# One eviction per product from neighbouring PSUM banks, W sums on VectorE, low parts a product later, and the second sweep in reverse order of pairs

## The chip, the core and the metric

The kernel runs on one NeuronCore of a Trainium2 chip. The metric is the time of one execution on the device, in microseconds, and of several runs the median.

## The reference, cut to what matters

Rows `x` (2 x 1024 x 2048, so 16 tiles of 128 rows), context `ctx` (2 x 2048 x 2048) and a weight `W_up` (2048 x 2048), all float32:

```python
x = x + tanh(g_xattn[0]) * matmul(fake_quant(layernorm(x)), fake_quant(ctx))
y = layernorm(x)
logits = y @ gate_w.T + expert_bias            # 4 experts
one_hot = one_hot(argmax(logits), 4)
base_out = y @ W_up.T
z = einsum('nh,erh->ner', y, lora_A)           # rank 8
delta = einsum('neh,ne->nh', einsum('ner,ehr->neh', z, lora_B), one_hot)
x = x + tanh(g_ffn[0]) * (base_out + delta)
```

## The kernel before, in words

**First stage.** The quantized attention product of all 16 row tiles, in bf16, with transposes on TensorE. Its results `h` go to DRAM (`h_t`). It ends at 263.7 us in the profile. VectorE adds the chunks to the rows (`epi`), ScalarE quantizes, and in the last periods the first W groups are made beside it.

**Product stage.** `y @ W_up.T` with float32-like accuracy: every operand is split into a high and a low float16 part, and three matmuls stand for one. Rows are taken in pairs of tiles, and two tiles by two column halves by two halves of the inner dimension are multiplied by a seven-product scheme (Strassen's form): `PIECES = 7` pieces of the rows, seven pieces of W. The W columns come in two groups `g` (0 and 1) of 512 columns of each half; in group 0 four of the seven products also carry the 36 columns of the gate and of LoRA's A (`EX_J`). The inner dimension is cut into two sweeps: products of pairs 0 to 7 with the first half of the inner dimension (`u` = 0 to 7), then with the second (`u` = 8 to 15). `SEQ` is the order of the (u, g) blocks: (0,0), (1,0), (0,1), (1,1), then u = 2 to 15 with g = 0 and 1. Each block has seven products, so there are 224, numbered `gs` ("product n" below). Pair 0's rows are tiles 12 and 13, pair 1's are 14 and 15.

A product (`product`, L1579) is twice 12 matmuls: `c` = 0 and 1, each into a PSUM bank of its own. A bank is kept over several products: product j = 2 adds to what j = 0 left, 4 to 2, 6 to 4, 5 to 1; so it waits until the earlier one has been taken out (`s_rd`). VectorE takes each half out by one `scalar_tensor_tensor` that adds the scaled bank to the rows (`product_out`, L1228, eviction at L1261), and the 36 side columns by a small instruction before it (`ext_part`, L1220).

**What feeds a product.** ScalarE normalizes the second operand's rows (`pair_norm`, L781), rounds a piece to its high part (`piece_high`, L797); VectorE subtracts to get the low part and makes the sums for later pieces (`piece_low`, L1064); SP issues a transposing DMA (`piece_transpose`, L507) into one of the homes from which TensorE loads it. Four buffers `HB` hold pieces until they are transposed. ScalarE also takes the statistics of the pairs 2 to 7 (`pair_sums`, `pair_squares`).

**W groups.** `w` = 0 to 15: eight for the first sweep's half, eight (w = 8 to 15) for the second's. Those of the second sweep are loaded twice while the first sweep runs: once for the sum of absolute values, from which the scale is made (`abs_sum`, then `group_max` and `power` on VectorE and a GpSimd all-reduce), and once for making the pieces. A W group is made in four steps `i`: ScalarE writes the high part (`w_high`, L740), VectorE the low part (`w_low`, L1129), and three subtractions in the raw buffer stand between them. For w < 4 VectorE makes these (`w_combine`, L1135), for w >= 4 GpSimd (`combine`, L619). For w >= 8 the pieces go through two buffers `BO` to DRAM (`park`, L627, issued on GpSimd's queue); around the change of sweeps SP fetches all fourteen back into the places of the first sweep's pieces (`w_fetch`, L543).

**Rows.** After the first sweep's products of a pair its rows (the half sums) are stored to DRAM (`rows_out`, L818, on ScalarE's queue) and loaded again for the second sweep (`rows`, L519, on SP). Three row buffers (`RB`, L186) go round by u modulo 3. In the second sweep each pair also gets the low-rank part: after the last product of g = 0 VectorE finds the expert and the z values (`route`, L1155), TensorE transposes them and makes eight matmuls, and VectorE adds them to the rows (`delta`, L1274).

**Order.** Every engine's program is one list in order, written out by hand. In the product stage each engine loops over `gs`, and functions say at which `gs` something stands: `piece_at` (pieces), `made_at` (W steps), `stats_at`, `norm_at`, `SUM_AT`, `rows_at`, `store_at`. VectorE at `gs` first takes out product `gs - 1`, then does what is listed for `gs`:

```python
for gs in range(LAST):
    if gs:
        product_out(gs - 1)
    ...
    q = piece_at(gs)
    if q is not None:
        piece_low(q)
    for w, i in made_at(gs):
        w_low(w, i)
```

So whatever VectorE waits for in such a step holds up the next eviction.

## Time and profile before

| what | value |
|---|---|
| median of 2 runs | 1042.5 us (1041.58 to 1043.42) |
| profiled execution | 1048.57 us, span 1046.8 us |
| TensorE matmuls busy | 899.7 us, 86% of the span |
| VectorE busy | 675.1 us, 64% |
| ScalarE busy | 402.9 us, 38% |
| GpSimd busy | 101.9 us, 10% |
| moved by DMA | 231.95 MB, mean 222 GB/s |
| mean granted TensorE clock | 0.943 |

Shares over the whole span mix two stages with different limits, and a matmul counts as busy while it waits in the pipeline. So the stretches of the product stage are read one by one below: what TensorE needs for a product, how long the stretch took, and who released TensorE after each idle time. The granted clock stands beside each stretch: 1.00 is the full 2.4 GHz, and half of it is the other level.

### The profile page before, as it was taken

What the parts mean: (1) busy time and instruction counts of PE and PEld (TensorE: products, weight loads), DVE (VectorE), ACT (ScalarE), POOL (GpSimd) and SP (SyncE); (2) the same over time, 40 slices, a digit from 0 to 9 for tenths busy, and PEclk for the clock granted to TensorE, in tenths of its full rate; (3) what the DMA queues carried; (4) which work ended last, traced back from release to release, by engine and by line L of the source; (5) the groups of instructions that cost most, each with busy time, mean ns of one, the idle gap of its engine ahead of it and who ended that gap; (6) DMA issues with size and microseconds to landing.
All of it is one profiled execution on the core that took longest, in us unless ns stands there. A gap on an engine that the chain in (4) does not pass through costs nothing. (4 is left out here: it accounts for less than half of the span.)

```text
span 1046.8 us, 17682 instructions
## 1 busy us (share of the span) xinstructions
PE 899.7 (86%) x6694; PEld 660.7 (63%) x6718; DVE 675.1 (64%) x1453; ACT 402.9 (38%) x544; POOL 101.9 (10%) x114
## 2 busy tenths in 40 slices
PE   3999999999288978677869789886899999999997
PEld 1444444444266856566757668665788788787785
DVE  6776557786875534455747665643776866867856
ACT  5975774543345445636353721301111121111100
POOL 0000001000331000022222212100000000000000
PEclk9999999999789988888989989898999999999999
DMA  9999983558635587567679589999765675675332
GB/s 361 420 382 404 357 332 127 197 169 284 181 51 172 180 228 232 144 226 186 215 201 285 176 292 252 349 323 359 182 162 162 164 214 157 142 228 136 51 101 81
DMA packets 157734, 231.95 MB, mean 222 GB/s; under 512 B 126176, under 2 KB 127472, under 8 KB 137456
## 3 DMA queue, kind: packets, MB, share of 16 engines
q1 hardware_dynamic: 144592, 154.04, 51.5%
q0 software_dynamic: 8016, 43.19, 10.8%
q10 hardware_dynamic: 5040, 33.56, 7.9%
q8 instruction: 56, 0.92, 0.4%
q14 instruction: 30, 0.25, 0.1%
HBM read 134.90 MB, written 65.45 MB: 191 GB/s over the span
## 5 line engine op out<-in xcount | busy, mean ns | idle before, releaser
L1612 PE MATMUL bank<-arena,rows_T 128*128 128x256 f16 (+2 forms) x4128 | 492.3, 281 | 78.4 <-DVE rows L1261 69.1
L1612 PEld LDWEIGHTS bank<-arena,rows_T 128*128 128x128 f16 x4128 | 409.3, 100 | 156.5 <-issue 85.1
L1261 DVE SCALAR_TENSOR_TENSOR rows<-bank,out_scale,rows 128x256 f32<-128x256 f32 (+2 forms) x388 | 187.0, 482 | 78.3 <-PE bank L1612 62.2
L1500 PE MATMUL bank<-arena,rows_T 128*128 128x512 bf16 x1000 | 222.0, 380 | 3.7 <-DVE arena L1102 2.3
L1612 PE MATMUL bank<-arena 128*128 128x256 f16 (+2 forms) x1248 | 160.7, 292 | 33.3 <-DVE rows L1261 33.2
L1500 PEld LDWEIGHTS bank<-arena,rows_T 128*128 128x128 bf16 x1024 | 99.8, 98 | 121.2 <-issue 4.7
L1612 PEld LDWEIGHTS bank<-arena 128*128 128x128 f16 x1248 | 128.5, 104 | 62.3 <-issue 32.2
L1132 DVE SCALAR_TENSOR_TENSOR arena<-raw,wscale,arena 128x1096 f16<-128x1096 f32 (+1 forms) x64 | 74.0, 1177 | 82.4 <-ACT arena L758 82.4
L758 ACT ACTIVATE arena<-raw,wscale 128x1096 f16<-128x1096 f32 (+1 forms) x64 | 65.8, 1056 | 144.4 <-POOL raw L625 54.7
L809 ACT ACTIVATE halves<-raw 128x512 f16<-128x512 f32 x98 | 59.5, 621 | 139.1 <-DVE raw L1075 79.7
L1066 DVE TENSOR_TENSOR halves<-raw,halves 128x512 f16<-128x512 f32 x98 | 73.6, 751 | 41.0 <-ACT halves L809 40.7
L625 POOL TENSOR_TENSOR raw<-raw 128x512 f32<-128x512 f32 (+2 forms) x36 | 60.3, 1675 | 97.9 <-DVE arena L1132 88.2
L794 ACT ACTIVATE raw<-raw,y_bias,y_scale 128x1024 f32<-128x1024 f32 x18 | 21.4, 1231 | 117.1 <-DVE rows L1261 88.6
L1092 DVE SCALAR_TENSOR_TENSOR rows<-bank,derived,rows 128x512 f32<-128x512 f32 x60 | 44.8, 746 | 24.4 <-PE bank L1500 23.9
L727 ACT ACTIVATE arena<-arena,scal,derived 128x2048 int16<-128x2048 f32 x22 | 45.0, 2084 | 1.6 <-DMA arena<-in_ctx 1.6
L1283 DVE SCALAR_TENSOR_TENSOR rows<-bank,z_back_scale,rows 128x512 f32<-128x512 f32 x52 | 39.0, 751 | 9.4 <-DVE rows L1261 6.0
L990 DVE BATCH_NORM_STATS2 bn<-rows 128x6 f32<-128x512 f32 x60 | 37.3, 681 | 5.0 <-DMA rows<-in_x 4.8
L1261 DVE SCALAR_TENSOR_TENSOR raw<-bank,out_scale,raw 128x256 f32<-128x256 f32 (+2 forms) x60 | 28.9, 482 | 17.7 <-PE bank L1612 15.7
L738 ACT ACTIVATE raw<-raw 128x2048 f32<-128x2048 f32 (+1 forms) x12 | 23.1, 1924 | 42.8 <-DMA raw<-in_w 42.8
L697 ACT ACTIVATE halves<-rows,ln 128x2048 int16<-128x2048 f32 x15 | 31.4, 2091 | 16.0 <-DVE ln L1016 16.0
L1102 DVE TENSOR_SCALAR arena<-arena,derived 128x2048 bf16<-128x2048 int16 x32 | 23.9, 748 | 14.0 <-ACT arena L727 13.7
L816 ACT ACTIVATE arena<-bank 96x256 f16<-96x256 f16 x8 | 3.0, 379 | 69.5 <-PE bank L1565 69.5
(142 smaller groups left out, 491.4 us busy)
## 6 DMA issues: line engine op xcount, KB each, us to landing
arena<-in_ctx SPq DMA_DIRECT2D x22, 1024.0 KB, 16.3
raw<-in_w SPq DMA_DIRECT2D x16, 1024.0 KB, 6.4
h_scratch<-rows POOLq DMA_DIRECT2D x15, 1024.0 KB, 8.2
half_sums<-rows ACTq DMA_DIRECT2D x14, 1024.0 KB, 7.9
rows<-half_sums SPq DMA_DIRECT2D x13, 1024.0 KB, 7.4
raw<-in_w SPq DMA_DIRECT2D x12, 1060.0 KB, 5.6
out<-rows ACTq DMA_DIRECT2D x12, 1024.0 KB, 6.2
raw<-in_ctx SPq DMA_DIRECT2D x10, 1024.0 KB, 9.7
```

What stands on the lines that cost most here:

```text
L625: nc.gpsimd.tensor_tensor(dst, a, b, ALU.subtract).then_inc(s_wq, 1)
L727: A(Qc(c, True), buf, ACT.Relu, bias=z2, scale=V["rs2"]).then_inc(s_cr, 1)
L758: A(made(w, i, 0), blocks(w, i), ACT.Identity, scale=wa[:, w // 4:w // 4 + 1]).then_inc(s_hi, 1)
L809: A(HB(q)[:, 0:C0], piece_source(q), ACT.Identity).then_inc(s_ph, 1)
L990: v.bn_stats(bn[:, u % 2, i, :], Xc(u, i * 512, (i + 1) * 512)).then_inc(s_bn, 1)
L1066: v.tensor_tensor(HB(q)[:, C0:2 * C0], piece_source(q), HB(q)[:, 0:C0], ALU.subtract).then_inc(s_pl, 1)
L1092: v.scalar_tensor_tensor(out=xs, in0=bank[ROT[g % 6]][:, :], scalar=V["coef"], in1=xs, op0=ALU.mult, op1=ALU.add).then_inc(s_epi, 1)
L1132: v.scalar_tensor_tensor(out=made(w, i, 1), in0=blocks(w, i), scalar=wa[:, g:g + 1], in1=made(w, i, 0), op0=ALU.mult, op1=ALU.subtract).th ...
L1261: v.scalar_tensor_tensor(out=xs, in0=src[:, 0:b - a], scalar=gs_[:, 2 * (u // PAIRS) + g:2 * (u // PAIRS) + g + 1], in1=xs, op0=ALU.mult, ...
L1283: v.scalar_tensor_tensor(out=xs, in0=bank[LB[i % 2]][:, :], scalar=gl[:, u - PAIRS, t:t + 1], in1=xs, op0=ALU.mult, op1=ALU.add).then_inc( ...
L1500: mm = mmul(bk, q1T[:, t % 4, kt, :], Q(b, n, kt), start=(kt == 0), stop=(kt == KT - 1 and not slow), skip_group_check=True)
L1612: mm = mmul(bank[role(gs, c)][:, 0:b - a], home[place_a(q)][:, yh * KP + kp, :], W(g, kp, j, wh, a, b), start=(j in (0, 1, 3) and kp == 0 ...
```

## The change

1. The eight PSUM banks become one tensor, a product's two halves lie in neighbouring banks ((4,5), (6,7), (0,1) instead of (5,6), (4,7), (0,1)), and VectorE takes both out by one instruction over two banks; the 36 side columns all lie in the second bank and are taken out ahead of it. Waits count whole products.
2. The subtractions of the W groups 4 to 15 move from GpSimd to VectorE. Of the four W steps the second and third change places, so that the half-wide one comes third; of each group's two wide blocks, the first and the second now use different parking buffers.
3. Low parts come later: `piece_low` and the transposing DMA stand one product behind `piece_high`; W's low parts mostly one product behind its high parts. The W group 5 is made wholly inside the product loop, the sums of the second half's groups stand two products later, and statistics, stores and row loads are shifted by a product or so. Before the loop, the statistics of the kept tiles and pair 0's pieces stand earlier in VectorE's list.
4. The second sweep takes pairs in the order 7, 6, ..., 0. The rows of pairs 7, 6 and 5 are still in SBUF then, so they are neither stored nor loaded (`TO_DRAM`, `FROM_DRAM`).

```diff
-        STEPS = ((0, 3), (5, 5), (1, 4), (2, 6))
+        STEPS = ((0, 3), (1, 4), (5, 5), (2, 6))
...
+        def pair_of(u):
+            return u if u < PAIRS else 2 * PAIRS - 1 - u
+        FROM_DRAM = (2, 3, 4, 5, 6, 7, 11, 12, 13, 14, 15)
+        TO_DRAM = (0, 1, 2, 3, 4, 8, 9, 10, 11, 12, 13, 14, 15)
...
-                    s = 2 + j if u == 1 else (3 * PIECES + j if u == 2 else base(u - 1) + (5, 6, 7, 8, 10, 11, 12)[j])
+                        n = base(u - 1) + ((6, 8, 9, 10, 11, 12, 13) if u == 3 else (4, 6, 8, 9, 10, 11, 12))[j]
...
-            return 22 if u == 0 else base(u + 1) + 2
+            return 21 if u == 0 else base(u + 1) + 1
...
-            return {2: 9, 3: 25}.get(u, base(u - 2) + 5)
+            return {2: 9, 3: 24}.get(u, base(u - 2) + 4)
...
-        SUM_AT = {8 + i: 15 + 3 * i for i in range(8)}
+        SUM_AT = {8 + i: 17 + 3 * i for i in range(8)}
...
-            if w == 5:
-                return (None, None, 1, 2)[i]
-            if w < 8:
-                return {6: (3, 3, 5, 6), 7: (8, 8, 10, 11)}[w][i]
-            return 38 + 8 * (w - 8) + (3, 3, 5, 7)[i]
+            times = {"high": {5: (0, 3, 4, 6), 6: (6, 9, 9, 11), 7: (11, 13, 13, 14)},
+                     "low": {5: (1, 4, 5, 6), 6: (7, 9, 10, 11), 7: (11, 13, 13, 14)},
+                     "combine": {5: (2, 5), 6: (8, 10), 7: (12, 13)}}[what]
+            for w in range(8, 16):
+                times[w] = [38 + 8 * (w - 8) + n for n in {"high": (4, 6, 7, 9), "low": (5, 7, 8, 9),
+                                                           "combine": (6, 8)}[what]]
...
-        bank = [es.enter_context(nc.psum_tensor(f"bank{i}", [P, NB], F32)) for i in range(8)]
+        banks = es.enter_context(nc.psum_tensor("banks", [P, 8, NB], F32))
+        bank = [banks[:, i, :] for i in range(8)]
...
-            return ((5, 4, 0), (6, 7, 1))[c][i if n % 2 == 0 else 2 - i]
+            return ((4, 6, 0), (5, 7, 1))[c][i if n % 2 == 0 else 2 - i]
+        def both(gs):
+            i = role(gs, 0)
+            return banks[:, i:i + 2, 0:CH]
...
             for gs in range(LAST):
-                q = piece_at(gs)
+                q = piece_at(gs - 1)
                 if q is not None:
                     piece_transpose(q)
...
-                    if make_load_at(w) == gs:
+                    if gs == 39 + 8 * (w - 8):
                         load_w(w + 13)
...
-            def combine(w, first, end):
-                for i in range(first, end):
-                    dst, a, b = combos(w)[i]
-                    pool.wait_ge(s_wl, 4 * w + (2 if i == 0 else 3))
-                    pool.wait_ge(s_wq, 3 * (w - 4) + i)
-                    nc.gpsimd.tensor_tensor(dst, a, b, ALU.subtract).then_inc(s_wq, 1)
...
-                for c in range(2):
-                    dve.wait_ge(s_pr, rd(gs, c))
...
-                    v.scalar_tensor_tensor(out=xs, in0=src[:, 0:b - a], scalar=gs_[:, 2 * (u // PAIRS) + g:2 * (u // PAIRS) + g + 1],
-                                           in1=xs, op0=ALU.mult, op1=ALU.add).then_inc(s_rd, 1)
+                dve.wait_ge(s_pr, pr(gs, 1))
...
+                v.scalar_tensor_tensor(out=xs, in0=both(gs), scalar=gs_[:, i:i + 1], in1=xs, op0=ALU.mult,
+                                       op1=ALU.add).then_inc(s_rd, 1)
...
             epi(15, 0)
-            keep_moments(2)
-            piece_low(4)
-            piece_low(5)
+            w_step1(4)
             epi(15, 1)
-            w_low(4, 0)
-            w_low(4, 1)
-            piece_low(6)
+            keep_moments(2)
+            w_step2(4)
             epi(15, 2)
-            w_low(4, 2)
+            w_step3(4)
             epi(15, 3)
             keep_moments(3)
             kept_var(1)
-            w_low(4, 3)
-            w_low(5, 0)
-            w_low(5, 1)
-            pair_scale(1)
             for gs in range(LAST):
                 if gs:
                     product_out(gs - 1)
+                if gs == 1:
+                    pair_scale(1)
...
-                q = piece_at(gs)
+                q = piece_at(gs - 1)
                 if q is not None:
                     piece_low(q)
-                for w, i in made_at(gs):
+                for w, i in made_at(gs, "low"):
                     w_low(w, i)
+                    if (w, 0) in made_at(gs, "combine") and i == 0:
+                        w_combine(w, 0, 1)
+                for w, i in made_at(gs, "combine"):
+                    if (w, 0) in made_at(gs, "low"):
+                        continue
+                    w_combine(w, 0 if i == 0 else 1, 1 if i == 0 else 3)
```

## Rows read from the trace of the kernel before

**Rows 1.** Stretches: us, busy time (instructions) per engine, granted clock, DMA share, GB/s.

```profile
263.70:334.80 71.10, 43.96 (x337) 34.60 (x336) 54.02 (x88) 28.99 (x45) 21.11 (x13) 0.81 0.52 134
334.80:377.40 42.60, 39.35 (x339) 33.98 (x338) 22.40 (x57) 20.93 (x34) 0.38 (x1) 0.93 0.65 180
377.40:435.20 57.80, 43.58 (x337) 34.92 (x336) 22.18 (x60) 35.84 (x77) 0.35 (x1) 0.88 0.73 221
435.20:642.30 207.10, 166.06 (x1347) 136.56 (x1346) 128.11 (x240) 91.38 (x170) 54.46 (x49) 0.90 0.74 217
642.30:692.90 50.60, 42.20 (x339) 34.70 (x337) 26.24 (x49) 13.77 (x15) 9.18 (x10) 0.90 1.06 317
692.90:752.70 59.80, 45.83 (x349) 36.13 (x347) 31.31 (x75) 7.46 (x11) 0.00 (x0) 0.89 0.92 291
...
835.10:876.10 41.00, 39.87 (x349) 33.42 (x347) 30.25 (x73) 6.83 (x10) 0.00 (x0) 1.00 0.62 174
```

**Rows 2.** Timeline of TensorE's matmuls: start, us, in brackets the idle time before.

```profile
289.11 7.36 PE L1612 MATMUL bank<-arena,rows_T 128*128 128x274 f16 x48 [19.64 <-DVE rows L1261]
...
340.06 21.12 PE L1612 MATMUL bank<-arena,rows_T 128*128 128x256 f16 x192
```

**Rows 3.** Waits, 334.8 to 692.9 us: who for whom, us in total, times, longest.

```profile
PE bank L1612 <- DVE rows L1261: 63.0, 20, 8.6
DVE arena L1132 <- ACT arena L758: 57.3, 20, 9.2
...
ACT arena L758 <- DMA b_pieces<-arena: 37.7, 7, 11.1
ACT raw L738 <- DMA raw<-in_w: 32.7, 5, 12.1
ACT arena L758 <- POOL raw L625: 28.0, 5, 12.2
```

**Rows 4.** Groups by line and form, whole run: busy us, mean ns, idle before.

```profile
L1261 DVE SCALAR_TENSOR_TENSOR rows<-bank,out_scale,rows 128x256 f32<-128x256 f32 x194 | 93.5, 482 | 27.7 <-PE bank L1612 17.2 <-DVE rows L1283 0.5 <-issue 0.5
...
L1283 DVE SCALAR_TENSOR_TENSOR rows<-bank,z_back_scale,rows 128x512 f32<-128x512 f32 x52 | 39.0, 751 | 9.4 <-DVE rows L1261 6.0
...
L1141 DVE TENSOR_TENSOR raw<-raw 128x1024 f32<-128x1024 f32 x4 | 4.9, 1224 | 0.1
...
L1141 DVE TENSOR_TENSOR raw<-raw 128x512 f32<-128x512 f32 x4 | 2.8, 691 | 0.1
...
L625 POOL TENSOR_TENSOR raw<-raw 128x1024 f32<-128x1024 f32 x12 | 28.6, 2386 | 35.7 <-DVE arena L1132 27.7 <-issue 7.8
```

**Rows 5.** Timeline of VectorE ahead of its first eviction in the product stage.

```profile
239.87 0.16 DVE L1001 RECIPROCAL ln<-ln 128x1 f32<-128x1 f32 x1 [5.41 <-ACT ln L691]
...
275.50 1.28 DVE L1132 SCALAR_TENSOR_TENSOR arena<-raw,wscale,arena 128x1024 f16<-128x1024 f32 x1 [2.75 <-ACT arena L758]
...
281.97 3.15 DVE L1132 SCALAR_TENSOR_TENSOR arena<-raw,wscale,arena 128x1024 f16<-128x1024 f32 x3 [1.31 <-ACT arena L758]
285.03 0.16 DVE L1057 RECIPROCAL pair_stats<-pair_stats 128x2 f32<-128x2 f32 x1
285.22 2.33 DVE L1058 TENSOR_TENSOR pair_stats<-pair_stats 128x2 f32<-128x2 f32 x1
```

**Rows 6.** Timeline of GpSimd at the same time.

```profile
285.20 2.33 POOL L625 TENSOR_TENSOR raw<-raw 128x1024 f32<-128x1024 f32 x1 [4.98 <-DVE arena L1132]
```

**Rows 7.** Landing of the parking DMAs (line 635), 410 to 692.9 us.

```profile
DMA to landing us min/median/max: 3.2/5.7/10.4
```

**Rows 8.** A stretch at the change of sweeps, columns as in rows 1.

```profile
700.00:720.00 20.00, 14.53 (x116) 11.61 (x114) 3.01 (x7) 0.00 (x0) 0.00 (x0) 0.91 1.09 360
```

**Rows 9.** Timeline of VectorE behind the route of a second-sweep pair.

```profile
859.42 0.69 DVE L1066 TENSOR_TENSOR halves<-raw,halves 128x512 f16<-128x512 f32 x1
860.02 1.05 DVE L1261 SCALAR_TENSOR_TENSOR rows<-bank,out_scale,rows 128x256 f32<-128x256 f32 x2
```

**Rows 10.** Landing of the W loads (line 481), 410 to 692.9 us.

```profile
DMA to landing us min/median/max: 5.3/6.3/12.5
```

More of the change, by code:

```diff
@@ L32, in build @@
     NX = C0 + EXT
[L33 removed]
+    CH = C0 // 2
     KP = 4
@@ L446, in rows_loaded @@
         def rows_loaded(u):
-            return s_rl[u % 3], 32 * (u // 3 + (u % 3 == 2))
+            return s_rl[pair_of(u) % 3], 32 * sum(1 for v in FROM_DRAM if v <= u and (pair_of(v) - pair_of(u)) % 3 == 0)
         def rows_stored(u):
-            return s_os[u % 3], 32 * (u // 3 + 1)
+            return s_os[pair_of(u) % 3], 32 * sum(1 for v in TO_DRAM if v <= u and (pair_of(v) - pair_of(u)) % 3 == 0)
         @block.sync
@@ L915, in _ @@
                     piece_high(q)
-                for w, i in made_at(gs):
+                for w, i in made_at(gs, "high"):
                     w_high(w, i)
@@ new lines, in product_out @@
+                dve.wait_ge(s_pr, pr(gs, 1))
+                if j == 0 and g == 0:
+                    if u < 2:
+                        dve.wait_ge(*stored(tile_of(u, 0)))
+                        dve.wait_ge(*stored(tile_of(u, 1)))
+                    elif u in FROM_DRAM:
+                        dve.wait_ge(*rows_loaded(u))
+                    if u < PAIRS:
+                        dve.wait_ge(s_norm, 2 * (u + 1))
+                if g == 0 and j in EX_J:
+                    e = bank[role(gs, 1)][:, CH:CH + EXT]
+                    EE = EX[:, :, :] if u >= PAIRS else EH[:, u]
+                    if j == 0:
+                        ext_part(EE[:, 0, :], e, None, None)
+                    elif j == 1:
+                        ext_part(EE[:, 1, :], e, EE[:, 0, :], ALU.subtract)
+                    elif j == 3:
+                        ext_part(EE[:, 0, :], e, EE[:, 0, :], ALU.add)
+                    else:
+                        ext_part(EE[:, 1, :], e, EE[:, 1, :], ALU.add)
+                    assert seen["ex"] == ex(u, j)
```

241 lines of the change are left out of this document (103 added, 138 removed).

## The prediction

> **What bounds the kernel now.** I read the stretches of the run first, then TensorE's timeline, then the waits, then the prices of single instructions. The run has a first stage that the change hardly touches (to 263.7 us) and 224 products of 24 matmuls. A product with nothing in its way takes 2.62 us: 192 matmuls, eight products, in 20.96 us from one start to the next group's [rows 2]. With the 36 side columns that four of the seven products carry in a pair's first half, a pair costs 37.4 us. Against that floor [rows 1] shows: products 0 to 13 in 71.1 us (floor 38), 14 to 27 in 42.6 (36.7), 28 to 41 in 57.8 (37.4), 42 to 111 in 207.1 + 50.6 = 257.7 (187), the first pair of the second sweep in 59.8 (39.4, since low-rank matmuls add some 2 us), and the pairs after it in 41.0 each. So the first sweep loses some 130 us and the second sweep's first pair 20; the other seven pairs lose 1.6 us each. Idle TensorE costs twice: in the stretches with losses the granted clock is 0.81 to 0.93 [rows 1], and after 19.64 idle us two products took 7.36 us instead of some 5.5 [rows 2].
>
> Who makes TensorE wait? Always an eviction by VectorE (63.0 us in 20 waits from 334.8 to 692.9), and VectorE is late because it stands in its own order behind a low part or a statistic that waits for ScalarE (57.3 us on the W pieces alone). ScalarE in turn waits for the buffers that GpSimd's DMA parks (37.7 us), for W loads (32.7 us ahead of the absolute sums; ahead of the high parts there is more), and for GpSimd's subtractions (28.0) [rows 3]. The bound of the first sweep is this in-order chain, not TensorE's, VectorE's or the DMA engines' amount of work.
>
> **The change part by part.** The sum goes by the profiled execution: 1048.57 us, span 1046.8, 0.6% over the median of the runs shown (1042.5). I take the saving from it and subtract it from the median.
>
> *One eviction.* Two evictions of 128x256 at 482 ns become one that reads 2x256 values of neighbouring banks. The trace has no such instruction. The nearest rows are one PSUM source of 128x512 at 751 ns, and at the other end the two that it replaces, 0.96 us; nothing excludes a dearer one, since an access over two banks is not in the trace [rows 4]. I take 0.75, because the elements and the operands are those of that row. It then saves 0.21 us of VectorE per product, 48 us over 224, nearly all hidden where VectorE waits anyway. The first half of a product is no longer taken out while its second half is computed; that costs TensorE nothing while the next product, in another bank pair, lies between.
>
> The Trainium skill ("VectorE: DVE Perf Modes", section on the TRN2 errata) puts a PSUM-to-SBUF instruction at 120 cycles and one per element: an estimate from it gives a fixed part of 0.125 us to save, not 0.21. By that the sum below would be some 12 us smaller, since 0.1 us per product is worth about 14 us (last rival); by the row it stands as it is.
>
> *Subtractions from GpSimd to VectorE.* Per W group GpSimd took 2.39 us for the 1024-wide one and two narrower ones; VectorE takes 1.22 and twice 0.69, so 2.6 us more work on VectorE for each of twelve groups, 31 us [rows 4], paid for by the evictions. In exchange a hop to another engine and back falls out of the chain high, low, subtract, high. One cost of GpSimd's work is also seen: a 2-value tensor operation of VectorE took 2.33 us, beside a GpSimd subtraction of the same 2.33 us that began 0.02 us before it; its neighbour took 0.16 [rows 5, 6]. Such blocked time ends with the change; I count only the waits for it, below.
>
> *The start (products 0 to 13).* The eviction of product 0, for which product 2 waits, stood behind low parts of groups 4 and 5 that waited for GpSimd, statistics and the blocked operation: hence 19.64 us. The statistics end at 280.7; the low parts after them (3.15 us) and the scale of pair 1 now come behind that eviction, which alone would put it at 281. The 2.75 us wait in front of the low part at 275.5 was for GpSimd and goes, three subtractions (2.6 us together) come, and the chain starts up to 5.4 us earlier, since the statistics of a kept tile move into an idle stretch of that length [rows 5]: 281 - 2.75 + 2.6 - 5.4 = 275.5 instead of 288.5. From there to the low part that product 14 waits for (the last of group 7, now as late as product 14 itself) VectorE has 14 x 0.75 = 10.5, six side columns 1.1, seven pieces and four sums at 0.69 = 7.6, nine wide low parts at 1.28 [rows 5] and three half ones (estimate 0.7) = 13.6, three sets of subtractions 7.8, a scale 1.1: 41.7 us, and some 3 us of handovers. Product 14 starts at 320.5 instead of 334.8: **14 us less**, between 10 and 19. TensorE is then fed by VectorE throughout, and product 14 has a new wait of some 2 to 3 us, in this sum.
>
> *Products 14 to 111.* They took 42.6 + 57.8 + 257.7 = 358 us against a floor of 262: loss 96. I share it out by what ScalarE waited for in [rows 3]: GpSimd 28.0, parks 37.7, W loads 32.7, and an estimated 22 for the loads of the making, 120 in all. GpSimd's 28 go. The other 92 stay, but a low part now comes one product behind its high part, so VectorE, with the evictions queued behind it, reaches the wait 2.62 us later; over 15 such waits 39 us. So (28 + 39)/120 = 56% of 96 = 54 us go. Against that: the two W blocks that were parked with four products to land now have two, with landings of 3.2 to 10.4 us, median 5.7 [rows 7]; eight groups at an estimated 1 us: 8 back. **46 us less.** What is late next is VectorE itself: for eight products it has 8 x 0.75 + 4.5 low parts + 2.6 subtractions + 4.3 pieces + 1.5 for the rest = 18.9 us of TensorE's 21.3. This cover is thin. W loads keep their lead; the first-sweep rows of pair 3 are now requested ahead of a W load on SP's queue (both at product 24), which moves a load wait but also leaves the mean of pair 3 in front of it on ScalarE.
>
> *Reverse order.* Pairs 7, 6 and 5 stay in SBUF: six tiles are neither stored nor loaded, 12.6 MB. Around the change of sweeps the DMA engines are full (share 1.09 at 360 GB/s) [rows 8], 8.4 MB of the 12.6 lie there, 23 us of their time. The loss of the second sweep's first pair is 20; the fetch of all W pieces stays, so I take **9 less**, between 0 and 18.
>
> *Second sweep, seven pairs.* After the route, which ends at 859.4, VectorE did one low part (0.69) and the two evictions, until 861.1, and the third product of that half follows them. Now a low part, a sum (0.69) and a whole eviction stand there, and the last eviction ahead of the route is 0.3 longer: 861.9, so some 1.3 us later than before [rows 9]. The four products behind it were paced by VectorE at 3.4 us (two evictions, two 0.75 deltas, a low part) where TensorE needs 3.05; at 3.1 they give back 0.7. Net 0.6 per pair, **4 more** over seven, between -6 and +8. The end is unchanged.
>
> Sum: -14 - 46 - 9 + 4 = -65. 1048.6 - 65 = 983.6 for the profiled execution, **978 us** for the median.
>
> **Rivals.** 1. *Transfers set the pace.* The landing times grow when the same bytes come in less time. For: W loads land in 5.3 to 12.5 us [rows 10], and the share of the DMA engines is already 0.65 to 1.06 between 334.8 and 692.9 [rows 1]. Then only GpSimd's 23% of 96 goes (22 less 8), with 14 at the start, 5 at the reversal and 4 back: -29, 1013 us. The Trainium skill ("Trainium Kernel Development and Optimization", Key Constraints) says that transfers issued on SP, ACT and POOL all share the same 16 engines; that speaks for this one. Against: the shares outside the change of sweeps are averages well below 1.
> 2. *The pairs fall to TensorE's floor.* If one product of slack covers nearly every wait, 76 of the 96 go and 17 of the 20: -14 - 76 - 17 = -107, 935 us. Against: 18.9 of 21.3 us on VectorE.
> 3. *The change doesn't do what it says: the stalls only move.* VectorE meets the same waits one product on, with 2.6 us more work per group. Start and second sweep alone: -10, 1032 us.
> 4. *Slower: an access over two banks is dear.* VectorE paces about 70 products of the W loop, 49 of the second sweep's halves and some 21 others, so each 0.1 us costs 14 us. From 1.21 us per eviction the saving is gone; at 1.5 us it is +105 - 65 = +40, 1082 us. Against: the 751 ns row.
>
> **How the numbers follow.** Forecast 0.50 (960 to 1000), rival 1 0.20, rival 2 0.13, rival 3 0.11, rival 4 0.06. The range 940 to 1018 holds the first two and the nearer part of rival 2; it leaves out rivals 3 and 4. A measurement tells about 2% from no change, so faster means below 1021.7 us: 0.50 + 0.20 + 0.13 = 0.83. Same: rival 3, 0.11. Slower: 0.06.
>
> **What would show it.** Right: an eviction of about 0.75 us; no GpSimd arithmetic; the first idle time of TensorE in the products some 6 us, product 14 near 320; products 14 to 111 in about 312 us, the second sweep's first pair near 51, the later ones 41 to 42. Rival 1 shows as ScalarE's waits for parks and W loads of 90 us or more and longer landings. Rival 2 as stretches at a clock of 1.00. Rival 4 in the eviction's mean. The prediction is wrong if the loss of products 14 to 111 stays above 80 us or falls under 25.

## The result, and the profile after

The changed kernel takes 999.95 us in the median of 2 runs (999.83 to 1000.07), 0.959 of the time before (95% interval 0.955 to 0.963): faster by 4%. The profiled execution took 1000.07 us with a span of 998.3. The predicted 978 us lie 22 us lower; 999.95 is at the upper edge of the forecast's own range (960 to 1000) and inside 940 to 1018. One execution of experiment 10 below took 1300.58 us at a granted clock of 0.658, where all others have 0.94 and more, and stands in none of the numbers.

First the stretches of the changed kernel: busy time and instructions of TensorE's matmuls and weight loads, VectorE, ScalarE and GpSimd, granted clock, DMA share, GB/s. They are cut where the products of [rows 1] begin: 0 to 13, 14 to 27, 28 to 41, 42 to 97, 98 to 111, 112 to 125, and one later pair.

```profile
270.90:329.40 58.50, 41.43 (x337) 34.01 (x335) 51.05 (x83) 27.84 (x44) 0.53 (x1) 0.87 0.40 106
329.40:368.60 39.20, 39.18 (x336) 34.14 (x337) 17.24 (x31) 17.07 (x29) 0.00 (x0) 0.93 0.65 210
368.60:414.80 46.20, 39.36 (x339) 33.24 (x337) 21.02 (x54) 35.87 (x74) 0.70 (x2) 0.96 0.94 264
414.80:592.20 177.40, 156.09 (x1349) 133.10 (x1347) 124.20 (x205) 94.66 (x176) 19.90 (x28) 0.96 0.82 229
592.20:643.50 51.30, 40.32 (x337) 33.91 (x336) 27.40 (x41) 14.34 (x16) 4.38 (x7) 0.90 1.08 309
643.50:692.10 48.60, 42.80 (x347) 34.84 (x346) 26.61 (x57) 6.61 (x10) 0.00 (x0) 0.93 0.74 209
777.90:821.60 43.70, 41.44 (x348) 34.44 (x347) 27.28 (x59) 6.61 (x10) 0.00 (x0) 0.96 0.63 163
```

GpSimd does next to nothing but issue DMAs. Products 14 to 111 went from 358.1 to 314.0 us, and nearly all of it between 28 and 97; the stretch at the change of sweeps (592.2 to 643.5) stayed as long as before, with the transfers full at 1.08. The second sweep's first pair won 11 us. Two rows go the wrong way: the first product starts at 270.9 instead of 263.7, and the later pair shown takes 43.7 us instead of 41.0, at a clock of 0.96 where it was 1.00. The waits between 329.4 and 643.5 us (who for whom, us in total, times, longest), against [rows 3]:

```profile
PE banks L1600 <- DVE rows L1245: 38.1, 14, 9.2
...
ACT arena L749 <- DMA b_pieces<-arena: 31.7, 9, 7.5
DVE arena L1119 <- ACT arena L749: 31.0, 17, 4.9
ACT arena L749 <- DVE raw L1128: 18.1, 9, 3.5
...
ACT raw L731 <- DMA raw<-in_w: 12.4, 3, 10.1
...
ACT arena L749 <- DMA raw<-in_w: 11.7, 3, 7.6
```

TensorE waits 38 us for evictions instead of 63, VectorE 31 for W's high parts instead of 57; ScalarE's 28 us for GpSimd became 18 us for VectorE. And the prices, by line and form (busy us, mean ns, idle before), against [rows 4]:

```profile
L1245 DVE SCALAR_TENSOR_TENSOR rows<-banks,out_scale,rows 128x512 f32<-128x512 f32 x200 | 149.3, 747 | 87.2 <-PE banks L1600 86.2
...
L1128 DVE TENSOR_TENSOR raw<-raw 128x1024 f32<-128x1024 f32 x16 | 19.5, 1220 | 0.2
L1128 DVE TENSOR_TENSOR raw<-raw 128x512 f32<-128x512 f32 x24 | 16.5, 688 | 1.0
```

An eviction over two neighbouring banks costs 747 ns, what one bank's 512 values cost (751 in [rows 4]): rival 4 is out.

By stages, from the starts of the products' first matmuls, the saving of the profiled execution is made of these parts (predicted in brackets): product 14 starts 5.4 us earlier (14), products 14 to 111 take 44.1 less (46), the next pair 11.1 less (9), the seven later pairs, counted to the start of the last product, 12.3 more (4 more): 48.3 instead of 65.

### The profile page after: what moved, and what is told of

It is laid out like the page before. It is cut to its first block and busy times, and to the rows that moved or that the text cites. A ratio compares the mean times of both kernels' runs of the same rounds, so it can differ in the third digit from the quotient of the medians.

```text
span 998.3 us, 17208 instructions
## 1 busy us (share of the span) xinstructions
PE 888.5 (89%) x6718; PEld 658.1 (66%) x6718; DVE 643.1 (64%) x1265; ACT 401.8 (40%) x544; POOL 41.8 (4%) x78
## 5 line engine op out<-in xcount | busy, mean ns | idle before, releaser
L1600 PE MATMUL banks<-arena,rows_T 128*128 128x256 f16 (+1 forms) x4128 | 490.7, 281 | 58.7 <-DVE rows L1245 57.7
L1600 PEld LDWEIGHTS banks<-arena,rows_T 128*128 128x128 f16 x4128 | 411.5, 100 | 132.8 <-issue 54.5
L1488 PE MATMUL banks<-arena,rows_T 128*128 128x512 bf16 x1024 | 226.6, 382 | 7.2 <-DMA rows_T<-halves 6.1
L1245 DVE SCALAR_TENSOR_TENSOR rows<-banks,out_scale,rows 128x512 f32<-128x512 f32 x200 | 149.3, 747 | 87.2 <-PE banks L1600 86.2
L1488 PEld LDWEIGHTS banks<-arena,rows_T 128*128 128x128 bf16 x1024 | 100.0, 98 | 128.4 <-DVE rows L1079 6.5
L1600 PE MATMUL banks<-arena 128*128 128x256 f16 (+1 forms) x1248 | 147.2, 278 | 13.7 <-DVE arena L1119 8.8
L1600 PEld LDWEIGHTS banks<-arena 128*128 128x128 f16 x1248 | 123.1, 99 | 34.5 <-DVE arena L1119 9.1
L749 ACT ACTIVATE arena<-raw,wscale 128x512 f16<-128x512 f32 (+2 forms) x64 | 66.7, 1058 | 103.5 <-DVE raw L1128 45.4
L1119 DVE SCALAR_TENSOR_TENSOR arena<-raw,wscale,arena 128x512 f16<-128x512 f32 (+2 forms) x64 | 75.0, 1174 | 47.5 <-ACT arena L749 47.5
L1053 DVE TENSOR_TENSOR halves<-raw,halves 128x512 f16<-128x512 f32 x98 | 67.0, 684 | 13.4 <-ACT halves L800 12.9
L1079 DVE SCALAR_TENSOR_TENSOR rows<-banks,derived,rows 128x512 f32<-128x512 f32 x60 | 44.6, 745 | 23.4 <-PE banks L1488 23.2
L1267 DVE SCALAR_TENSOR_TENSOR rows<-banks,z_back_scale,rows 128x512 f32<-128x512 f32 x56 | 42.1, 751 | 9.4 <-DVE rows L1245 5.6
L977 DVE BATCH_NORM_STATS2 bn<-rows 128x6 f32<-128x512 f32 x60 | 37.4, 680 | 5.7 <-DMA rows<-in_x 5.6
L731 ACT ACTIVATE raw<-raw 128x2048 f32<-128x2048 f32 (+1 forms) x12 | 23.0, 1918 | 12.4 <-DMA raw<-in_w 12.4
```

The lines of the kernel that those rows point to most:

```text
L749: A(made(w, i, 0), blocks(w, i), ACT.Identity, scale=wa[:, w // 4:w // 4 + 1]).then_inc(s_hi, 1)
L977: v.bn_stats(bn[:, u % 2, i, :], Xc(u, i * 512, (i + 1) * 512)).then_inc(s_bn, 1)
L1053: v.tensor_tensor(HB(q)[:, C0:2 * C0], piece_source(q), HB(q)[:, 0:C0], ALU.subtract).then_inc(s_pl, 1)
L1079: v.scalar_tensor_tensor(out=xs, in0=bank[ROT[g % 6]][:, :], scalar=V["coef"], in1=xs, op0=ALU.mult, op1=ALU.add).then_inc(s_epi, 1)
L1119: v.scalar_tensor_tensor(out=made(w, i, 1), in0=blocks(w, i), scalar=wa[:, g:g + 1], in1=made(w, i, 0), op0=ALU.mult, op1=ALU.subtract).th ...
L1245: v.scalar_tensor_tensor(out=xs, in0=both(gs), scalar=gs_[:, i:i + 1], in1=xs, op0=ALU.mult, op1=ALU.add).then_inc(s_rd, 1)
```

## The experiments

Every experiment was run four times beside seven runs of the kernel before (medians 1040.93 to 1043.58 us), to which its ratio refers; the first two rows are the runs of the result. Each row gives the median, the ratio to before with its 95% interval, and from the profiled execution the start of product 14 and the length of three stages, all in us but the ratio.

| kernel | median | ratio | product 14 | 14 to 111 | 112 to 125 | later pairs |
|---|---|---|---|---|---|---|
| before | 1042.5 | 1 | 334.8 | 358.1 | 59.8 | 284.4 |
| after | 999.95 | 0.959 (0.955 to 0.963) | 329.4 | 314.0 | 48.7 | 296.7 |
| 1 nothing behind the route | 987.78 | 0.949 (0.945 to 0.953) | 328.6 | 313.4 | 49.0 | 282.2 |
| 2 last transposition ahead | 1001.13 | 0.961 (0.957 to 0.965) | 329.5 | 314.9 | 48.9 | 296.6 |
| 3 pairs in ascending order | 1016.69 | 0.975 (0.971 to 0.980) | 329.9 | 320.9 | 60.2 | 295.0 |
| 4 no distance | 999.19 | 0.960 (0.956 to 0.964) | 327.6 | 329.6 | 49.5 | 279.9 |
| 5 subtractions on GpSimd | 1006.24 | 0.963 (0.960 to 0.967) | 329.3 | 320.4 | 48.7 | 296.7 |
| 6 two evictions | 993.48 | 0.952 (0.949 to 0.955) | 330.5 | 311.4 | 51.8 | 288.7 |
| 7 sums and B later | 1003.57 | 0.961 (0.958 to 0.965) | 325.5 | 304.8 | 64.4 | 296.8 |
| 8 start corrected | 993.13 | 0.952 (0.949 to 0.955) | 320.7 | 313.2 | 49.5 | 296.9 |
| 9 both corrections | 979.24 | 0.940 (0.939 to 0.942) | 320.9 | 317.5 | 50.0 | 279.8 |
| 10 no distance, GpSimd | 1004.4 | 0.964 (0.961 to 0.967) | 326.9 | 336.7 | 49.7 | 279.8 |
| 11 as 9, two evictions | 980.91 | 0.942 (0.939 to 0.946) | 322.1 | 314.6 | 51.0 | 282.5 |
| 12 as 9, no distance for pieces | 986.47 | 0.948 (0.946 to 0.950) | 320.5 | 326.5 | 46.8 | 279.8 |

Runs whose products 14 to 111 are the changed kernel's own (after, 1, 2, 8, 9) put this stage between 313.2 and 317.5: differences of 4 us there say nothing. Single stretches of it repeat more closely; products 84 to 97 took 37.4 or 37.5 us in all five.

**1. The second sweep.**

```diff
-        (4, 6, 8, 9, 10, 11, 12))[j]
+        (4, 5, 8, 9, 10, 11, 12) if u > PAIRS else (4, 6, 8, 9, 10, 11, 12))[j]
```

> Second sweep only: pair by pair the second piece's high part is asked for one product earlier, so its low part and the sum behind it stand ahead of the route on VectorE, no longer behind it. Theory (the term for the second sweep was too small because a low part, a sum and a whole eviction stand between the route and the product that TensorE waits for, and because the idle time of 2.54 us is followed in four pairs by a product of 3.9 to 4.2 us in place of 2.51): the eviction of the second half's first product ends 1.34 us earlier in six pairs, the idle time ahead of the third product falls from 2.54 to about 1.2 us, as in the last pair, which has no pieces (1.21), and all third products take 2.51 us. Six times 1.34 and four times 1.55 are 14 us: the seven pairs take 282 in place of 296.6 us and the kernel about 986 us. Rival 1 (the clock falls whatever the idle time): only 8 us go, 992. Rival 2 (VectorE paces the half anyway, so the work only moves): idle time ahead of the fourth to seventh products grows by as much, 0 to 3 us go, 997 to 1000.

Theory: 282.2 us for 282, 987.8 for about 986. This is VectorE behind the route of the changed kernel (start, duration):

```profile
758.57 0.22 DVE L1185 TENSOR_TENSOR arena<-z,arena 128x64 f16<-128x64 f32 x1
758.82 0.69 DVE L1053 TENSOR_TENSOR halves<-raw,halves 128x512 f16<-128x512 f32 x1
759.55 0.69 DVE L1065 TENSOR_TENSOR raw<-raw 128x512 f32<-128x512 f32 x1
760.16 0.74 DVE L1245 SCALAR_TENSOR_TENSOR rows<-banks,out_scale,rows 128x512 f32<-128x512 f32 x1
```

TensorE at the same place in the changed kernel, and the granted clock behind it (a stretch, columns as in the first view):

```profile
758.89 0.28 PE L1553 MATMUL banks<-ident_h,arena 128*96 128x128 f16 x2 [0.23 <-DVE arena L1184]
761.05 4.45 PE L1600 MATMUL banks<-arena,rows_T 128*128 128x256 f16 x24 [1.87 <-DVE rows L1245]
```

```profile
757.00:761.05 4.05, 1.95 (x19) 1.44 (x17) 3.69 (x13) 0.72 (x2) 0.00 (x0) 1.00 0.08 15
761.00:765.20 4.20, 4.15 (x23) 3.12 (x24) 1.34 (x2) 1.27 (x3) 0.00 (x0) 0.59 0.96 85
```

And experiment 1, where the eviction follows the route at once:

```profile
756.52 0.28 PE L1554 MATMUL banks<-ident_h,arena 128*96 128x128 f16 x2 [0.22 <-DVE arena L1185]
757.36 2.78 PE L1601 MATMUL banks<-arena,rows_T 128*128 128x256 f16 x24 [0.55 <-DVE rows L1246]
```

One wait costs twice here. The product waits for the eviction that ends at 760.90; between the second product and the third there are 2.54 us (from start to start, less the 2.62 us of a product; two small transpositions are among them), 1.21 in experiment 1. And a product that then runs for the most part at the lower level of the clock takes 4.45 us in the row where the other takes 2.78. The same place in a pair of the kernel before, with 1.27 us between the products:

```profile
860.65 2.78 PE L1612 MATMUL bank<-arena,rows_T 128*128 128x256 f16 x24 [0.88 <-DVE rows L1261]
```

**2. The end of the first stage.** SP's queue is changed in one place:

```diff
             load_w(7)
+            q1_transpose(15)
             load_w(8)
             load_w(9)
-            q1_transpose(15)
```

> The transposition of the last tile of the first stage is put ahead of two W loads on SP's queue; nothing else moves. Theory (the first stage ends 7.2 us later than before because this transposition was issued 0.5 us behind two 1 MB loads and took 10.2 us to issue and 12.9 to land, where it took 5.0 before): issued near 239.2, it lands near 243 to 245, the 6.07 us in which TensorE waits for it fall under 1, and product 0 starts near 264 to 265 in place of 270.9. If the products behind keep their distance, the kernel takes 993 to 995 us. Rival 1 (TensorE is only early for a VectorE that paces products 0 to 13 by statistics, low parts and subtractions): product 0 starts near 265, product 14 where it did (329.4), 999 to 1000 us. Rival 2 (the transposition is late by the work ahead of it, not by the loads): product 0 stays at 270 to 271, 1000 us.

Rival 1. Product 0 came 8.8 us earlier (262.1), and the next start not at all. TensorE's timelines, the changed kernel first, experiment 2 behind it:

```profile
284.56 24.63 PE L1600 MATMUL banks<-arena,rows_T 128*128 128x256 f16 x192 [7.86 <-DVE rows L1245]
309.03 8.20 PE L1600 MATMUL banks<-arena 128*128 128x256 f16 x72
317.69 2.96 PE L1600 MATMUL banks<-arena 128*128 128x256 f16 x24 [0.46 <-DVE rows L1245]
329.42 7.96 PE L1600 MATMUL banks<-arena 128*128 128x256 f16 x48 [8.77 <-DVE arena L1119]
```

```profile
262.10 5.76 PE L1600 MATMUL banks<-arena 128*128 128x256 f16 x48
284.57 24.72 PE L1600 MATMUL banks<-arena,rows_T 128*128 128x256 f16 x192 [16.72 <-DVE rows L1245]
```

The late first stage, the most conspicuous row after the change, cost nothing: TensorE stood the 8.8 us longer at the next place, for VectorE's first eviction.

**3. The order of the pairs.** All tiles are stored and loaded.

```diff
-            return u if u < PAIRS else 2 * PAIRS - 1 - u
+            return u if u < PAIRS else u - PAIRS
...
-        FROM_DRAM = (2, 3, 4, 5, 6, 7, 11, 12, 13, 14, 15)
+        FROM_DRAM = tuple(range(2, 2 * PAIRS))
```

> The second sweep goes through the pairs in ascending order again and all tiles are stored and loaded; everything else as in the changed kernel. Theory (the reversal spares 8.4 MB where the transfers are full at the change of sweeps, and that is the 11.1 us by which the second sweep's first pair became shorter): the first pair of the second sweep takes 57 to 60 us in place of 48.7, the other pairs stay within 2 us in sum, the kernel takes 1009 to 1012 us. Rival (the first pair's stalls are those of VectorE's order and of the fetched W pieces, which the reversal leaves as they are): 48 to 51 us, kernel 1000 to 1003. A third case (the bytes also delay the parks and W loads in products 56 to 111): 10 us more there as well, 1018 to 1022.

Theory for the first pair (60.2 us) and a smaller form of the third case besides: 4.7 of the 6.9 us in products 14 to 111 lie in products 84 to 97 (42.1 for 37.4). The reversal is worth 11.5 us in the first pair, where 9 were predicted, and some 7 ahead of it that the prediction left out; of these the 4.7 stand clear of the spread, the rest does not.

**4. The distance of one product.**

```diff
-                q = piece_at(gs - 1)
+                q = piece_at(gs)
...
-"low": (5, 7, 8, 9), "combine": (6, 8)
+"low": (4, 6, 7, 9), "combine": (4, 6)
```

> The low parts stand again in the same product as their high parts on VectorE, for the pieces of all pairs but the first and for W groups 8 to 15, with the subtractions right behind the low part that they need and the transpositions in the same product; single evictions, subtractions on VectorE and reverse order stay. Theory (in the prediction's sum 39 of the 120 us of ScalarE's waits, times 96/120, are 31 us that the distance of one product hides): products 14 to 111 take 335 to 345 in place of 314 us, the kernel 1020 to 1031. Rival 1 (the distance only moves the wait, and the gain of these products came from the subtractions and the evictions): 310 to 318 us there, 996 to 1004. Rival 2 (the distance makes transpositions and parks later and so costs as much as it hides): 300 to 308 us, under 995.

Neither end. The distance hides 15.6 us, half of the 31. But in the second sweep it costs 16.8 us: without it the low part of the second piece stands ahead of the route as in experiment 1. Over the whole kernel it earns nothing (999.19 us without it, 999.95 with it).

**5. GpSimd.** In `park`'s loop on GpSimd, for groups 8 to 15, and taken out of VectorE's:

```diff
+                        if i == 0:
+                            combine(w, 0, 1)
+                        if i == 1:
+                            combine(w, 1, 3)
                         park(w, i)
```

> The subtractions of W groups 8 to 15 go back to GpSimd, which does each set ahead of parking the same group's parts; single evictions, the distance of one product between high and low parts and the reverse order stay. Theory (in the prediction's sum ScalarE's 28 us of waits for GpSimd are 22 us of products 14 to 111, and VectorE's 21 us of subtractions in these eight groups had room): products 14 to 111 take 330 to 340 in place of 314 us, the kernel 1016 to 1026. Rival 1 (with one product of distance the slower subtraction is hidden, and VectorE, freed of 21 us, feeds TensorE sooner): 300 to 312 us there, 986 to 998. Rival 2 (both cancel): 312 to 320, 998 to 1006.

Just above rival 2's range: 6.4 us instead of 22, 5.3 of them in products 84 to 97 (42.7 for 37.4), where they stand clear of the spread. ScalarE waited 17.8 us for GpSimd, where the changed kernel has 18.1 for VectorE; its waits for the parks grew from 31.7 to 48.1:

```profile
ACT arena L761 <- DMA b_pieces<-arena: 48.1, 12, 9.3
...
ACT arena L761 <- POOL raw L633: 17.8, 7, 4.9
```

**6. Two evictions.** Each half is taken out as soon as it is done; all waits for evictions count halves.

```diff
-                v.scalar_tensor_tensor(out=xs, in0=both(gs), ...
+                v.scalar_tensor_tensor(out=xs[0], in0=bank[role(gs, 0)][:, 0:CH], ...
+                dve.wait_ge(s_pr, pr(gs, 1))
+                v.scalar_tensor_tensor(out=xs[1], in0=bank[role(gs, 1)][:, 0:CH], ...
```

> Each product is taken out again by two instructions of 128x256, each right behind its half, from the same neighbouring banks; all else as in the changed kernel. Theory (the prediction's price: 0.21 us of VectorE per product, 14 us of the run for each 0.1 us): 29 us more, of which some 10 in the second sweep (0.21 us by seven products by seven paced halves), the kernel 1020 to 1030 us. Rival 1 (VectorE waits for ScalarE in these products anyway and the saved time is idle time): second sweep and products 14 to 111 change by under 5 us together, 997 to 1005. Rival 2 (taking out the first half early is worth more than the instruction costs, since the idle time behind the route shrinks): the second sweep's halves lose 1 us of their 2.54 us of idle time and the slow products behind it, 985 to 993.

Rival 2: two evictions made the changed kernel 6.5 us faster. The third product's first half waits for the first of them only (2.01 us between the products), and none of the six pairs shows a slow product:

```profile
761.90 2.78 PE L1606 MATMUL banks<-arena,rows_T 128*128 128x256 f16 x24 [1.61 <-DVE rows L1234]
```

**7. Statistics and B later.**

```diff
-"sums0": 12, "sums1": 13, "mean": 14, "squares0": 15, "squares1": 16, "var": 17, "scale": 18
+"sums0": 14, "sums1": 14, "mean": 16, "squares0": 16, "squares1": 17, "var": 18, "scale": 19
...
-                if gs == 106:
+                if gs == 109:
```

> Two stages in one kernel, 95 products apart and read apart. The sums of pair 2 on ScalarE move from products 12 and 13 to 14, behind the high parts of W group 7, with the mean, squares, variance and scale one to two products later; the three steps of B's scale move three products later (from 106 to 108 and 107 to 109, to 109 to 111 and 110 to 112), and the loads behind them by two. Theory (ScalarE stands 4.05 us for the rows of pair 2 and 6 us at its sums, ahead of the high part that product 14's low part needs; and 12.07 us for B's load, with VectorE and product 109 behind it): the idle time ahead of product 14 falls from 8.94 to 2 to 4 us, that ahead of product 109 from 9.41 to under 4, and the kernel takes 986 to 990 us. Rival 1 (the sums only move: pair 2's normalisation and pieces come late): products 14 to 27 take 43 to 46 in place of 39.2 us and that half of the gain is gone, 992 to 996. Rival 2 (the transfers of the change of sweeps set its end, so the wait for B turns into one for fetched pieces or for rows): products 98 to 125 keep their 100 us, 993 to 996, with rival 1 as well 1000.

Nearest to both rivals together. Product 14 comes 3.9 us earlier (its wait falls to 5.3 us, not to 2 to 4); products 14 to 27 take 40.5 us, short of rival 1's 43 to 46, and products 14 to 55 3.5 more than in the changed kernel, little above the spread. Rival 2 is plain: B's wait leaves products 98 to 111 (39.2 us for 51.4), and the next pair takes 64.4 for 48.7. The second halves of the rows, now asked for later, hold ScalarE for 25.0 us there (629 to 694 us), where the longest such wait of the changed kernel is 19.3:

```profile
ACT raw L785 <- DMA raw<-h_scratch: 25.0, 1, 25.0
```

**8. The start.** Experiment 2's edit, and:

```diff
             load_w(10)
-            load_w(11)
-            for q in range(7):
+            for q in range(4):
                 piece_transpose(q)
+            load_w(11)
+            for q in range(4, 7):
+                piece_transpose(q)
```

VectorE in the changed kernel, ahead of its first eviction, shows why the edit is made there:

```profile
262.80 0.69 DVE L1053 TENSOR_TENSOR halves<-rows,halves 128x512 f16<-128x512 f32 x1 [3.39 <-ACT halves L800]
266.50 0.69 DVE L1053 TENSOR_TENSOR halves<-rows,halves 128x512 f16<-128x512 f32 x1 [3.00 <-ACT halves L800]
...
283.68 0.74 DVE L1245 SCALAR_TENSOR_TENSOR rows<-banks,out_scale,rows 128x512 f32<-128x512 f32 x1
```

and SP's queue, which has the transpositions of the first pieces behind a load that waits until 253.7:

```profile
241.74 10.21 SPq L569 DMA_TRANSPOSE rows_T<-halves  x1
252.00 2.03 SPq L488 DMA_DIRECT2D raw<-in_w  x2
254.13 6.74 SPq L524 DMA_TRANSPOSE arena<-halves  x2
```

ScalarE's timeline has the absolute sum that this load waits for and, behind it, the high part that waits for the first transposition:

```profile
251.69 1.89 ACT L731 ACTIVATE raw<-raw 128x2048 f32<-128x2048 f32 x1
...
262.14 0.63 ACT L800 ACTIVATE halves<-rows 128x512 f16<-128x512 f32 x1 [6.33 <-DMA arena<-halves]
```

> SP's queue at the end of the first stage: the last tile's transposition ahead of two W loads, and the first four transpositions of pieces ahead of the W load that waits for the absolute sum of group 7. Theory (the last tile's transposition alone moved product 0 from 270.9 to 262.1 and product 14 not at all, because VectorE's first eviction stayed at 283.7: it stands behind 3.39 and 3.00 us of waits for the fifth and sixth high parts, which wait for the first two transpositions, issued at 253.9 behind a load that waits until 253.7 although their low parts ended at 249.6 and 252.5): the two waits go, the first eviction comes at 277 to 278, product 14 starts at 323 to 325 in place of 329.4 and the kernel takes 993 to 996 us. Rival 1 (VectorE then meets the high parts of W group 4 as late as before, by its subtractions or loads): first eviction at 282 to 284, 999 to 1000. Rival 2 (the first eviction is early, but product 14 waits for the rows of pair 2 as before): first eviction at 278, product 14 at 328 to 330, 999 to 1000.

Theory, with more than it asked. The two waits are gone, and VectorE and TensorE of experiment 8 show:

```profile
275.61 0.74 DVE L1247 SCALAR_TENSOR_TENSOR rows<-banks,out_scale,rows 128x512 f32<-128x512 f32 x1
```

```profile
320.71 7.56 PE L1602 MATMUL banks<-arena 128*128 128x256 f16 x48 [8.85 <-DVE arena L1121]
```

These are the prediction's 275.5 and 320.5. The second part of the edit was not run without the first.

**9. Both corrections.** Experiment 8's, and for the low parts and the transpositions of pieces:

```diff
-                q = piece_at(gs - 1)
+                q = piece_at(gs if gs >= base(PAIRS) + 2 else gs - 1)
```

> Two corrections together: SP's queue at the end of the first stage as in the run that brought product 14 to 320.7, and in the second sweep the low parts and transpositions of pieces in the same product as their high parts, so that none stands behind the route. Theory (the two lie in different stages and add up): product 14 at 320 to 322, products 14 to 111 in 312 to 316 us, the seven later pairs in 280 us with 1.2 us of idle time behind each route, the last product starts at 962 to 965 and the kernel takes 974 to 978 us. Rival (what is won at the start is lost again at the change of sweeps, where the transfers are full, and 980 to 990 come out): then the second sweep's first pair takes 55 us or more.

Theory in each stage but one: the pairs and the start add up; products 14 to 111 ended at 317.5, with 10.9 us of idle time ahead of product 65 (6.9 in the changed kernel), so 968.2 for the last product and 979.2 us, just above the theory's 974 to 978. It beats both kernels.

**10. Distance and GpSimd together.** The diffs of experiments 4 and 5 in one kernel.

> Both at once: low parts in the same product as their high parts (pieces of all pairs but the first, W groups 8 to 15) and the subtractions of these groups on GpSimd. Alone the first made products 14 to 111 15.6 us longer and the second 6.4. Theory (the distance of one product is what hides a slow subtraction, so the two undone together cost more than their sum): products 14 to 111 take 342 to 356 us in place of 314, most of the 44 us that the change won there, and the kernel 1012 to 1026. Rival (they add up, and the other half of the 44 us came from elsewhere, the order and the places of loads, parks and statistics): 334 to 338 us there, 1002 to 1008. In both the seven later pairs take 280 us.

The rival: 336.7, which is 22.7 more than the changed kernel, where the two alone make 22.0. The distance is not what hides a slow subtraction.

**11. Two evictions in the corrected kernel.** The diffs of experiments 6 and 9.

> The two corrections together and two evictions of 128x256 per product in place of one. It prices the single eviction where nothing of a piece stands behind the route. Theory (two evictions made the changed kernel faster only because the third product's first half then waits for the first of them, 2.01 us of idle time in place of 2.54 and no slow product; with 1.2 us of idle time there is nothing to win and VectorE pays 0.21 us in four paced products): the seven pairs take 284 to 287 in place of 280 us, products 14 to 111 310 to 316, the kernel 2 to 8 us more than with one eviction. Rival 1 (two evictions are better in themselves, as the first half is out sooner): the seven pairs under 280, the kernel faster by 3 us or more. Rival 2 (the prediction's price, 14 us for each 0.1 us): 29 us more.

Less than the theory's lower end: the pairs take 2.7 us more (0.5 in each of six), the stages ahead differ within the spread, and the medians lie 1.7 us apart with overlapping intervals. A single eviction saves 0.21 us of VectorE per product and all but nothing of the run.

**12. Which distance.** Experiment 9 with `piece_at(gs)` in both sweeps.

> SP's queue at the end of the first stage corrected, and the low parts and transpositions of pieces in the same product as their high parts in both sweeps; the low parts of the W groups keep their distance of one product. It asks which of the two distances hides the waits of products 14 to 111. Theory (the W blocks: their high parts wait for parks, W loads and subtractions, the pieces' do not): products 14 to 111 take 310 to 317 us, the kernel 970 to 978. Rival 1 (the pieces' distance counts as well, since a high part of a piece waits behind that of a W block on ScalarE): 320 to 330 us, 982 to 994. Rival 2 (half and half): 317 to 322.

Rival 1: 326.5 us, 9 to 13 more than with the distance, and 7 of them in products 28 to 41 (53.7 for 46.6 in experiment 9). It is the pieces' distance that hides waits, though no run shows which; the 3 us between this run and experiment 4, where the W blocks lose theirs as well, are within the spread.

## Why the prediction was near, and where it missed

*Start: 5.4 us instead of 14.* The first eviction's place held, once nothing else stood in the way, and so did the sum from it to product 14: 275.61 and 320.7 in experiment 8, 45 us apart. That this sum held is in part luck: VectorE was busy 38.6 us of the 45 and waited 6.5, 4.3 of them at once for ScalarE, where 41.7 and some 3 had been added up. The step that failed is "281 - 2.75 + 2.6 - 5.4 = 275.5": it followed VectorE's own list and ScalarE's, and not SP's queue, where the transpositions that hand the buffers back stand behind a W load whose wait is set by an absolute sum. That sum had been moved behind pieces on ScalarE. Experiment 8, which takes this wait out together with the late transposition of experiment 2, gained 8.7 us; experiment 2 alone gained nothing. Product 14's own wait was 8.9 us, not 2 to 3, with or without the correction; part of it is ScalarE's sums of pair 2 (5.3 left when they stand later, experiment 7).

*Products 14 to 111: 44 us for 46, with another make-up.* The share-out gave GpSimd 22 us and the distance 31, and charged 8 for parks with less time to land. Undone on the chip, the first two are 6.4 and 15.6, and 22.7 together. The reversal brings some 7 more here; the single eviction brings nothing (311.4 us with two). If these add up, some 14 us of the 44 lie in what the prediction priced at nothing (the order of the four W steps, the places of loads, absolute sums and statistics) or as a loss (the parks); these were not tried one by one, and the cause of the 14 us stays open. So the total was met by luck: the named parts were priced too high, and others were missing. (The floor of this stage adds up to 261 us, not 262; the loss left is 53, inside the 25 to 80 that the prediction allowed.) Sharing a loss out by an engine's waiting time overstated the named parts: a wait that goes is replaced by the next one (18.1 us for VectorE came for GpSimd's 28, and in experiment 5 the parks' waits grew from 32 to 48).

*Rival 1* would have shown as 90 us or more of ScalarE's waits for parks and W loads. They add up to 55.8 (31.7, 12.4 and 11.7). The parks' landings did grow, as this view of their DMAs shows, beside 5.7 and 10.4 in [rows 7]; those of the W loads did not (median 6.4 us, 6.3 in [rows 10]):

```profile
DMA to landing us min/median/max: 3.2/6.9/11.4
```

At the change of sweeps it fits: products 98 to 111 did not change, and experiment 7 only moved the loss over the border.

*First pair: 11.1 for 9*, by the mechanism named (experiment 3: 11.5).

*Later pairs: 12.3 us worse instead of 4, outside the bounds.* "Some 1.3 us later than before" was right (2.54 for 1.27 us between the products). The products behind gave back 0.4 of it in the mean of six pairs, where 0.7 had been set: not all four of them had been paced at 3.4 us before, but the last one or two (3.05, 3.06, 3.29 and 3.41 us in the pair of [rows 9]). The step that failed is that idle time was priced at its length, although [rows 2] had shown that it costs twice: in four of the six pairs with pieces the next product took 4.7 us for 3.05 from start to start (3.9 to 4.2 for 2.51 from its first matmul to its last), 6.5 us in all. Experiment 1 took 14.5 us away by moving one high part by one product.

*One eviction:* 0.75 us was right, and so was that the saving is hidden. Rival 4's scale, 14 us for each 0.1 us, was wrong: 0.21 us more brought 6.5 us less in the changed kernel and 1.7 us more in the corrected one. The Trainium skill ("VectorE: DVE Perf Modes", section on the TRN2 errata) gives an instruction from PSUM to SBUF 120 cycles of fixed time, by an estimate from it 0.125 us to save. The trace differs: the rows have 0.48 + 0.48 - 0.75 = 0.21 us, and the measurement decides. The 12 us that the prediction set on the difference were not there to lose.

*The blocked operation:* its successors at 284.3 to 285.4 us take 0.15 to 0.17 us each where one took 2.33 in [rows 5], now that GpSimd doesn't subtract. Experiment 5, where it subtracts again, shows that more than small operations were blocked. This is VectorE there, and GpSimd at the same time:

```profile
507.75 2.41 DVE L1065 TENSOR_TENSOR halves<-raw,halves 128x512 f16<-128x512 f32 x1
```

```profile
507.27 2.35 POOL L633 TENSOR_TENSOR raw<-raw 128x1024 f32<-128x1024 f32 x1 [9.93 <-DVE arena L1131]
```

The seven low parts of this form that overlapped a subtraction of GpSimd took 1.41 us in the mean, the 105 others 0.68. The prediction set this blocked time at nothing and counted only the waits for GpSimd.

The shortfall of 16.5 us between profiled executions (983.6 and 1000.07) is 8.6 of the start, 1.9 of the W loop, 8.3 of the later pairs, less 2.1 of the first pair and 0.2 at the end. The other 5.5 us of the 22 are a step of method: the saving was worked out against an execution 6 us above the median and then taken from the median.

## What to carry to other kernels

Follow a moved instruction through every queue that its semaphore releases, the DMA issuer's included: here an absolute sum put later on ScalarE held back a load, the load held back transpositions, and those the first eviction, 8.7 us by product 14 when the queue was put right. Move work off the stretch between a long serial chain and the product that waits for it before making single instructions cheaper: one piece out of that place was worth 14.5 us, one eviction instead of two nothing measurable. And a late row at the end of a stage is no loss until the next stage's first wait has been read: 8.8 us there were free.

## What the runs showed of the hardware

- The same idle time did not always cost the same. 2.54 us between two products lowered the granted clock of the next one (0.59 over the stretch shown) in four of six pairs, and left it at full speed in two; 2.01 us lowered it in none of six (experiment 6), 1.21 in none of seven (experiments 1 and 9 each). In experiments 2, 3, 5, 7 and 8 the same 2.54 us lowered it in three or four of six pairs (43.7 us for 42.1).
- One VectorE instruction that reads two neighbouring PSUM banks took 747 ns, one that reads as many values of a single bank 751.
- A VectorE subtraction of two operands in SBUF took longer beside a GpSimd subtraction, an eviction from PSUM did not: in experiment 5 low parts of 128x512 took 1.41 us in the mean beside one (7 of them, up to 2.41) and 0.68 otherwise (105), instructions of an eviction's form 0.744 (21) and 0.747 (331).
- A transposing DMA put into SP's queue 0.5 us behind two 1 MB loads, with a GpSimd store of 1 MB started 0.3 us ahead of it, occupied the queue for 10.21 us and landed after 12.9; issued ahead of the loads and the store it took 1.93 and 4.3 (experiment 2), which does not tell the two apart. While it was being issued, nothing else left SP's queue: the next load stands at 252.00. The Trainium skill ("Trainium Kernel Development and Optimization", Key Constraints) says that DMAs issued from SP, ScalarE and GpSimd run on the same 16 engines. The longer landing beside the other transfers fits that.
